# Projected rows of the node update: indirect scatters from GpSimd in place of ScalarE's DMA

## The diff under test

ScalarE's DMA of `g_rows` to `g_table`, one of 512 rows for each chunk, is gone. GpSimd now stores the same rows with four indirect DMAs of 128 rows each (a scatter without an add), to row numbers that it makes once with an iota at the start of the stage. In its program the four scatters of chunk k-3 stand in step k behind `x_bias` of chunk k and ahead of the pair sums of chunk k+1, and they wait until ScalarE has written `g_rows` of chunk k-3. ScalarE waits for four times as many counts before it writes a `g_rows` buffer again, and at the end of the stage.

```diff
--- before.py
+++ after.py
@@ -867,7 +867,8 @@
         mean_c, mid_c, x1_c, h_c, hs_c = (sb(x, [P, CHUNK]) for x in ("mean_c", "mid_c", "x1_c", "h_c", "hs_c"))
         res, x1 = sb("res", spread), sb("x1", [P, 2] + spread[1:])
         g_rows = sb("g_rows", [P, 2] + spread[1:])
-        dinv = sb("dinv_u", [P, 4, CHUNK])
+        dinv, node_at = sb("dinv_u", [P, 4, CHUNK]), sb("node_at", [P, NCHUNK * QUARTERS], I32)
+        numbered = ctx.enter_context(nc.semaphore("numbered"))
         pieces, left = sb("pieces", [P, 2, QUARTERS, PIECES, FEATURES], BF16), sb("left", spread)
         top, top_one, many = sb("top", [P, 2, QUARTERS]), sb("top_one", [P, 1]), sb("many", [P, 2])
         stats, moments, dev, inv, shift = norm_tiles(sb)
@@ -920,7 +921,15 @@
                     pool.wait_ge(res_ready, c + 1)
                     nc.gpsimd.tensor_tensor(x_bias[:, b, :, :], x_rows[:, b, :, :], t["b2b_r"][:, :].unsqueeze(1).to_broadcast(spread),
                                             ALU.add).then_inc(biased, 1)
-
+                if live(3):
+                    c, b, used = live(3)
+                    pool.wait_ge(g_ready, c + 2)
+                    for q in range(QUARTERS):
+                        pool.indirect_dma_start(g_table, bass.IndirectOffsetOnAxis(ap=node_at[:, c * QUARTERS + q:c * QUARTERS + q + 1], axis=0),
+                                                g_rows[:, b, q, :], None).then_inc(g_stored[b], 16)
+
+            nc.gpsimd.iota(node_at[:, :], pattern=[[P, node_at.shape[1]]], base=0, channel_multiplier=1).then_inc(numbered, 1)
+            pool.wait_ge(numbered, 1)
             pool.sem_inc(pair23, 2)
             pool.sem_inc(biased, 2)
             pipeline(NCHUNK, DEPTH, step)
@@ -1070,7 +1079,8 @@
                     c, b, used = live(3)
                     act.wait_ge(projected, c + 1)
                     nc.scalar.activation(acc[:, bass.ds(c * CHUNK, CHUNK)], flat(pd), ACT.Copy).then_inc(acc_ready, 1)
-                    act.wait_ge(g_stored[b], used * 16 + 16)
+                    if used > 0:
+                        act.wait_ge(g_stored[b], used * 16 * QUARTERS)
                     if c >= 2:
                         act.wait_ge(split, (c - 1) * 3)
                     nc.scalar.activation(g_rows[:, b, :, :], pc[:, :, :], ACT.Copy).then_inc(g_ready, 1)
@@ -1084,8 +1094,6 @@
                 if live(3):
                     c, b, used = live(3)
                     act.wait_ge(g_ready, c + 2)
-                    act.dma_start(g_table[bass.ds(c * CHUNK, CHUNK), :].rearrange("(q p) n -> p q n", p=P),
-                                  g_rows[:, b, :, :]).then_inc(g_stored[b], 16)
                     act.wait_ge(t_stored[b], used * 16 + 16)
                     nc.scalar.activation(pieces[:, b, :, 0, :], g_rows[:, b, :, :], ACT.Copy).then_inc(first_piece, 1)
                 if live(4):
@@ -1099,12 +1107,11 @@
             act.sem_inc(g_ready, 1)
             for b in range(2):
                 act.sem_inc(x1_stored[b], 16)
-                act.sem_inc(g_stored[b], 16)
                 act.sem_inc(t_stored[b], 16)
             pipeline(NCHUNK, DEPTH, step)
             for b in range(2):
                 act.wait_ge(x1_stored[b], (NCHUNK + 1 - b) // 2 * 16 + 16)
-                act.wait_ge(g_stored[b], (NCHUNK + 1 - b) // 2 * 16 + 16)
+                act.wait_ge(g_stored[b], (NCHUNK + 1 - b) // 2 * 16 * QUARTERS)
                 act.wait_ge(t_stored[b], (NCHUNK + 1 - b) // 2 * 16 + 16)
```

## The computation

```python
# first network, then residual and layer norm
h = relu(concat([x[col], edge_attr], 1) @ W1a + b1a) @ W1b + b1b
agg = segment_sum(h, row) / maximum(cnt, 1.0)[:, None]
x = layernorm(x + relu(concat([x, agg], 1) @ W2a + b2a) @ W2b + b2b)
# second network: three layers
h = relu(x @ lin0_w + lin0_b)
for l in range(3):
    hw = h @ conv_w[l]                       # the projected rows
    msg = hw[src] * (dinv[src] * dinv[dst])[:, None]
    agg = segment_sum(msg, dst) + conv_b[l]
    h = relu(batchnorm(agg, l))
x = layernorm(x + h @ lin1_w + lin1_b)
```

## Where the time went without the edit

| | before |
|---|---|
| time, median of 3 (us) | 6287.5 (6266.62 to 6289.41) |
| the profiled execution's own time (us) | 6287.31 |
| its span (us) | 6285.4 |
| node update, first load of partial sums to last `g_rows` (us from the span's start) | 3250.9 to 3524.4 |
| in the stretch 3300 to 3500: busy of PE, DVE, ACT, POOL (us of 200) | 161.3, 175.3, 120.1, 90.1 |
| in the same stretch: DMA share, GB/s, granted TensorE clock | 0.97, 274, 1.00 |
| GpSimd over the whole span | 4651.0 us, 74% |

### Its profile

The page is one execution under the profiler, slowest core; times in us unless marked ns, Lnnn a source line. Parts: engine busy times, 40 slices in busy tenths (PEclk is TensorE's granted clock), DMA queues, the critical chain, the costliest instruction groups (busy, mean ns, idle before and its releaser), DMA issues. The chain is left out here.

```text
span 6285.4 us, 92174 instructions
## 1 busy us (share of the span) xinstructions
PE 4929.5 (78%) x27196; PEld 3362.2 (53%) x27196; DVE 3578.7 (57%) x11841; ACT 1261.8 (20%) x2610; POOL 4651.0 (74%) x3769
## 2 busy tenths in 40 slices
PE   2677767777777777777747799999799998798987
PEld 2555555555555555555534465555455555455555
DVE  4677778777777777777748433334333334233334
ACT  0122223323333333333325200001000001000002
POOL 1688888888888888888864477777577777577776
PEclk8899999989988898988979899999899999899998
DMA  7666666677677777777769656666565655565654
GB/s 263 115 104 116 111 121 124 123 132 126 125 133 135 140 133 140 135 133 135 143 126 281 218 202 204 204 199 205 171 210 196 206 196 189 177 212 193 205 193 146
DMA packets 758305, 1039.97 MB, mean 165 GB/s; under 512 B 113695, under 2 KB 641056, under 8 KB 736365
## 3 DMA queue, kind: packets, MB, share of 16 engines
q1 hardware_dynamic: 256308, 564.47, 28.0%
q0 software_dynamic: 296896, 265.75, 27.8%
q10 hardware_dynamic: 204666, 204.34, 9.9%
HBM read 731.49 MB, written 302.73 MB: 165 GB/s over the span
## 5 line engine op out<-in xcount | busy, mean ns | idle before, releaser
L803 POOL DMA_INDIRECT sums<-total,target x1568 | 2520.4, 1607 | 531.3 <-issue 306.3
L1238 POOL DMA_INDIRECT c_rows<-g_table,src_all x2064 | 1994.3, 966 | 768.5 <-issue 669.2
L1389 PE MATMUL c_dense<-c_a_part,c_t_part 128*128 128x512 bf16 x7056 | 1565.8, 382 | 54.5 <-issue 28.0
L696 PE MATMUL ps_a<-key_at,low_at 128*128 128x448 bf16 x3962 | 876.7, 369 | 607.3 <-ACT a_out L753 343.3
L1389 PEld LDWEIGHTS c_dense<-c_a_part,c_t_part 128*128 128x128 bf16 x7056 | 695.4, 99 | 882.9 <-issue 90.0
L1378 PE MATMUL c_ps<-c_pick,c_rows 128*128 128x192 f32 x4128 | 795.6, 352 | 185.5 <-DMA c_rows<-g_table,src_all 185.5
L696 PEld LDWEIGHTS ps_a<-key_at,low_at 128*128 128x128 bf16 x3962 | 377.3, 105 | 1053.0 <-issue 474.3
L1378 PEld LDWEIGHTS c_ps<-c_pick,c_rows 128*128 128x128 f32 x4128 | 759.5, 209 | 237.6 <-DMA c_rows<-g_table,src_all 201.1
L665 PE MATMUL ps_rows<-mixed_w,mixed 128*128 128x128 f32 x3136 | 658.9, 294 | 178.5 <-DVE pick L584 178.4
L625 DVE TENSOR_SCALAR key_at<-iota_k,key_all 128x784 bf16<-128x784 f16 x1981 | 749.7, 435 | 0.0
L1275 DVE TENSOR_TENSOR acc<-acc,c_dense 128x512 f32<-128x512 f32 x168 | 115.6, 688 | 1051.4 <-PE c_dense L1389 1051.4
(11 more groups left out here) (177 smaller groups left out, 3717.6 us busy)
## 6 DMA issues: line engine op xcount, KB each, us to landing
c_a_part<-a_matrix SPq DMA_DIRECT2D x168, 1792.0 KB
index_b<-index SPq DMA_DIRECT2D x196, 512.0 KB
a_matrix<-a_out ACTq DMA_DIRECT2D x64, 1568.0 KB
mixed<-in_attrT SPq DMA_DIRECT2D x196, 256.0 KB
c_rows<-g_table,src_all POOLq DMA_INDIRECT x2064
c_t_part<-t_table SPq DMA_DIRECT2D x21, 1344.0 KB, 12.8
part<-sums SPq DMA_DIRECT2D x100, 258.0 KB, 6.2
sums<-total,target POOLq DMA_INDIRECT x1568
```

Of the source, the lines that this page charges most:

```text
L696: last = nc.tensor.matmul(ps_a[g][:, :, :].rearrange("p a w -> p (a w)"), low_at[:, j % 2, q, :], key_at[:, j % 2, q, bank[0] * plan.part: ...
L803: pool.indirect_dma_start(sums[k], bass.IndirectOffsetOnAxis(ap=target[:, b, q:q + 1], axis=0), total[:, b, q, :], None, compute_op=ALU.ad ...
L1238: pool.indirect_dma_start(rows[:, m % RING, q, :], None, g_tables[layer % 2], bass.IndirectOffsetOnAxis(ap=src_all[:, at], axis=0)).then_i ...
L1389: last = nc.tensor.matmul(ps_d[U % 2][:, :].rearrange("f (k d) -> f k d", d=NODES_A), t_part[:, G % 2, h, piece * FEATURES:(piece + 1) * F ...
```

## A guess before measuring

The prediction took DMA to bound the node update, then a ring of 15.0 us a step: 21 steps 5.1 us longer give 107 us, plus 2 at the end, so 6287.5 + 109, about 6396 us (6355 to 6445).

## Measured

New time over old: 1.0193, so slower.

The kernel after takes 6401.5 us (median of 4, 6392.6 to 6410.5), the one before 6284.3 us beside it (median of 4). The ratio is 1.0193, with a 95% interval of 1.0177 to 1.0209: 117 us slower.

What follows compares the result with a forecast made beforehand.

Steps and rivals of the forecast that it cites:

- What bounded the stage before: Node update: bound by DMA, engines 97% busy from 3300 to 3500 us, GpSimd's pair sums waiting for loads of partial sums.
- The ring and its length: Node-update step: 6.8 us to `g_rows`, 5.2 for four scatters, 3.0 for pair sums; 15.0 us, 5.1 more than before.
- upper side: Scatters in the node update: if each costs as much as the adding one, four take 7.2 us, sum 42 us higher.
- cheaper side: Node update: if pair sums and `total_n` run quicker without DMA and VectorE beside them, some 15 to 25 us lower.
- nearly fit: GpSimd in the node update: by busy time, four added indirect DMAs a chunk nearly fit into its idle half.
- The number of steps: Node update: scatters of chunks 0 to 20 stand ahead of pair sums, so 21 steps grow, 107 us.
- The end of the stage: End of the node update: the last scatters land perhaps 2 us later than the last store of the pieces did.
- sum of 109 us: Whole kernel: 109 us added to 6287.5, from 107 us of longer steps and 2 us at the stage's end.
- The strongest way to the other side: GpSimd gets `g_rows` earlier, scatters hide in 5.4 idle us a step, time stays 6287 us; within half a per cent: 0.06.

## Looking back

### Why the prediction was right, and where it was short

The main cause: the four scatters stand between `g_rows` of chunk k-3 and the pair sums of chunk k+1, for which `total_n` of chunk k+1 waits, and `g_rows` itself comes 6.9 us after the start of `total_n` of chunk k. That closes a ring through VectorE, ScalarE and GpSimd, and a step grew from 9.8 us in the mean to 14.7. The 24 steps of the node update took 331.6 us in place of 228.3, 103 of the 117 us measured.

**What bounded the stage before.** The prediction said DMA, from a share of 97% and from GpSimd waiting 75.9 us of 200 for the loads of partial sums. Both are read rightly, but that wait was not on the path. In a step in the middle of the stage before, the second pair sum ended at 3408.40, 2.6 us before the next `total_n` started at 3411.01, and from 3300 to 3500 us no `total_n` waited for a pair sum. VectorE was busy 175.3 of the 200 us, and its largest wait was for a product of TensorE. Two rows of the kernel before, a group of instructions (busy us, mean ns, then the idle time ahead of them) and a wait (us in total, times, longest):

```profile
L941 DVE TENSOR_TENSOR total_n<-total 128x516 f32<-128x516 f32 x20 | 23.2, 1158 | 0.7
...
DVE res L977 <- PE po L1035: 14.8, 18, 1.6
```

So a step before was as long as VectorE's own operations and this wait. Whether DMA, at 97%, would have allowed a shorter one is not shown. The forecast doesn't hang on it, as it takes the step of 9.92 us as read. After the change the DMA share is 64%, and it is GpSimd for which `total_n` waits.

**The ring and its length.** Forecast were 6.8 us to `g_rows`, 5.2 for four scatters and 3.0 for the pair sums, 15.0 in all; measured 6.9, 0.3 for the wait to end, 4.8, 2.5 and 0.2, 14.7 in all. A scatter of 128 rows costs what the kernel's gathers cost, 0.96 us and a gap of 0.30, and not the 1.55 us of the adding scatters, the dearer price that the prediction kept for its upper side. The pair sums came out shorter, 1.28 and 1.27 us in place of 1.27 and 1.74. VectorE is idle when they run now; before, the second ran beside VectorE's `some_d`, which took 1.77 us in place of 0.68. The prediction named this as the cheaper side. GPSIMD Engine Reference, § 1 Specifications, of the Trainium skill says that GpSimd shares its way into SBUF with VectorE where that reads two SBUF inputs; these pair sums agree.

The other half of the cheaper side, a quicker `total_n`, didn't come: it took 1.58 us where 1.45 were read. GpSimd's `x_bias` started 0.25 us ahead of it, and it ended 0.57 us behind the end of `x_bias`; the shortest `total_n` of this kernel took 0.70 us. Nor does TensorE set the length of the ring, though `g_rows` is its product: its last product of `hs_c` ended at 3411.05, and ScalarE came to it at 3411.16. ScalarE had waited for VectorE's `shift`, as it did for 83.4 us of 200, and it takes two other operations (`x` and `acc`) ahead of `g_rows`. Whether `g_rows` ahead of them shortens the ring was not tried.

**That it is a ring and no mere wait.** With GpSimd's wait for `g_rows` put in and no scatter, the kernel took 6285.2 us beside 6278.5 us, which is no change, and the steps were as long as before (228.1 us): 6.9 to 7.1 us to the end of `g_rows`, 0.1 for the wait to end, 2.5 for the pair sums and 0.2 up to `total_n` are just the 9.7 to 9.9 us of a step. With two scatters, and ScalarE storing the other half, it took 6339.6 us beside 6278.5 us and the steps 276.9 us; with four the steps took 331.6 us. Each scatter in the ring costs its own 1.26 us in each of the 21 steps where pair sums follow it: 26 us by that count, 24 and 27 us as measured. With all four scatters kept, but of a chunk two steps older and behind the pair sums, with four buffers for `g_rows` in place of two, the steps took 262.2 us and the kernel 6339.8 us beside 6286.2 us. So two thirds of the added time of the steps, 69 of 103 us, hang on the place; the other 34 us stay when the place is cured, and what they consist of is open. The prediction held that the scatters "nearly fit" into GpSimd's idle time by their amount; they would not have fitted for free.

**The number of steps.** 21 steps of 5.1 us gave 107 us; measured were 103.3 us between the first and last `total_n`. The count is right: 21 steps went from 9.75 us in the mean to 14.72, 104.3 us in all. The ring is 0.3 us shorter than forecast, the steps before were 0.2 us shorter in the mean than the one read, and the first three steps, which have no scatters in the ring, became 1 us shorter together.

**The end of the stage.** Forecast 2 us, because the last scatters would land later; measured 5.9 us, for another reason. ScalarE's waits for all stores were over 39.4 us after the last `total_n`, where before it was 40.3 us, so the landings cost nothing. The last scatter ended at 3635.38 us and these waits were over at 3636.7 us, but GpSimd's queue stayed in the drain that closes the stage until 3643.6 us, and the convolution's first load went out at 3644.83. The queue's instructions at that line (duration min/median/max in ns, first and last start):

```profile
L856 POOLq DRAIN  x1: 13389/13389/13389, 3630.2 to 3630.2; - x1
...
L856 ACTq COMPARE_BRANCH  x1: 33/33/33, 3636.7 to 3636.7; - x1
```

**The start of the stage.** Missing from the sum: 8.0 us. The iota that makes the row numbers takes 0.21 us, but it began 6.9 us into the stage, and the two signals that let SyncE load the first chunks stood behind it; SyncE waited 7.8 us. With the signals ahead of the iota the first `total_n` came 10.2 us into the stage, as before the change, in place of 18.2; the next three steps then took 2.6 us longer.

The sum of 109 us was thus near the 117 us measured with the ring right to 0.3 us of 15, one term 4 us too large, one 4 us too small and with the wrong cause, and one of 8 us left out. That the first two of these errors cancel is luck. The strongest way to the other side, that `g_rows` comes early enough for the scatters to hide in GpSimd's idle time, did not happen: GpSimd waited up to 6.4 us for it in a step, 81.3 us in a stretch of 200.

### What to carry to other kernels

Before work is put into an engine's idle half, look at what it must wait for and what stands behind it in that engine's order: if the one comes late in a step and the other starts the next step, the work closes a ring, and once the ring is as long as the step, every us of it counts in every step, however idle the engine is. Putting the wait alone into the kernel tells whether the ring without the work is longer than the step, and half the work tells the slope. An engine's large wait need not be on the path either: GpSimd's 75.9 us for loads before the change held up no `total_n` in the same 200 us. A plain store of whole chunks has no need of GpSimd; the Trainium skill says the same, DMA: Bandwidth & Descriptors, § SWDGE vs HWDGE vs iDMA, where it gives plain transfers to the queues of SyncE and ScalarE, and here one DMA of 512 rows on ScalarE's queue took 0.4 to 1.0 us of that queue where four scatters took 4.8 us of GpSimd. Signals that open a stage belong ahead of anything else that their engine does there.

### What the runs showed that was not expected

- Operations of GpSimd and VectorE can shut each other out for their whole length. With `x_bias` and the pair sums back to back on GpSimd for 3.7 us, an `hs_c` of 0.68 us that began 0.06 us ahead of them in the trace lasted 4.33 us, and over the stretch its mean was 2470 ns in place of 679. How much of the gain of moving the scatters by one chunk that took was not measured. SBUF — State Buffer, § SBUF: two separate sides, of the Trainium skill calls the shared ports an exclusive lock for the whole instruction, and not a split of bandwidth; these rows agree with that, as GpSimd's three ran at their shortest times and `hs_c` ended 0.56 us behind them. They don't agree with what the same passage says of who wins, whichever starts first: by the trace `hs_c` began first and still ended last, behind all three.
- The drain that ends the stage on GpSimd's queue ran until about 8.2 us behind the end of the last scatter where four scatters came last (13.4 us long in each of four kernels), and 4.2 us where two did (6.74 us long), though all stores had landed before. What it does in that time is open.
- GpSimd's first instruction of the node update, the iota, began 6.3 to 7.2 us into the stage in the five kernels that have it. Before the change such a time could lie unseen behind the first loads, as GpSimd's first pair sum began 7.5 us into the stage. Its cause was not tried.
- The granted clock of TensorE from 3300 to 3500 us was 1.00 before and 0.82 after, with TensorE idle for about 5 us in each step while VectorE waited. From 3422 to 3426 us it was 0.50, which is 1.2 in place of 2.4 GHz, after 5.0 us without a matmul: there `pd`, TensorE's last product of `hs_c`, took 1.91 us in place of the 1.64 of the step before, ended at 3426.00, and held up `acc` and `g_rows` by 0.2 us, so that the step took 14.90 us in place of 14.67. Seven of the 21 steps took 14.9 us, which is 2 us of the 117.
